# A graph network on one core: when the first places of a gather ring are given back, and how landings are reported

### What does this kernel compute?

```python
# x: 2500 x 256; src, dst: 40000 edges, dst sorted; edge_attr_128, edge_attr_64
def gat_conv(x, src, dst, W, a_s, a_d, b, heads, ch):
    h = (x @ W).reshape(-1, heads, ch)
    al_s = jnp.einsum('nhc,hc->nh', h, a_s)
    al_d = jnp.einsum('nhc,hc->nh', h, a_d)
    e = jax.nn.leaky_relu(al_s[src] + al_d[dst], NEG_SLOPE)
    m = jax.ops.segment_max(e, dst, num_segments=N)
    ex = jnp.exp(e - m[dst])
    denom = jax.ops.segment_sum(ex, dst, num_segments=N)
    alpha = ex / denom[dst]
    out = jax.ops.segment_sum(alpha[:, :, None] * h[src], dst, num_segments=N)
    return out.reshape(-1, heads * ch) + b
...
# layer 0: self loops are added to the edges
h1 = relu(gat_conv(layernorm_relu(x), ..., heads=4)); x = x + gat_conv(h1, ..., heads=1)
# layer 1, on h = layernorm_relu(x)
node_proj = h @ W_node + b_node
m1 = node_proj[src] * (dist @ W_dist + b_dist)
m2 = edge_h @ W_edge + b_edge
m = tanh(concatenate([m1, m2], axis=1) @ W_comb)
s = segment_sum(m, dst); x = x + s / norm(s)
```

### Which lines change?

Both layers: for the first 32 pairs the step at which the ring's place is given back is loaded by GpSimd from a table. The table holds, for each pair, the number of steps up to the pair's last one, made from the last destination of the pair's second tile during the set-up. Later pairs keep p + 20. Landings are reported by pair instead of by tile, still 24 tiles behind; both tiles of a pair count on one semaphore.

```diff
-LANDING = 32
-BEHIND = 24
+LANDING = 16
+BEHIND = 12
+EXACT = 32
...
+    k.release = k.sb("release", [1, EXACT], I32)
...
-    def report(self, pool, t):
-        pool.wait_ge(self.landing[t % LANDING], 16 * (t // LANDING + 1))
-        pool.sem_inc(self.landed, 1)
+    def report(self, pool, q):
+        pool.wait_ge(self.landing[q % LANDING], 32 * (q // LANDING + 1))
+        pool.sem_inc(self.landed, 2)
     def gather(self, k, pool, table_dram, t):
-        if t >= BEHIND:
-            self.report(pool, t - BEHIND)
+        if t % 2 == 0 and t // 2 >= BEHIND:
+            self.report(pool, t // 2 - BEHIND)
         pool.indirect_dma_start(self.ring[:, t % (2 * RING), :], None, table_dram,
                                 bass.IndirectOffsetOnAxis(ap=k.tile_src[:, t:t + 1], axis=0)
-                                ).then_inc(self.landing[t % LANDING], 16)
+                                ).then_inc(self.landing[t // 2 % LANDING], 16)
...
+        sp.wait_ge(after_ready, 1)
+        sp.dma_start(k.release[:, :].rearrange("a (p n) -> a p n", n=2), after_i[0:EXACT // 2, :]
+                     ).then_inc(k.release_in, 16)
...
         link(dve.tensor_tensor(key_f, key_i, pair_i, ALU.add))
+        dve.tensor_scalar(after_i, key_f, 1.0, None, ALU.add).then_inc(after_ready, 1)
...
             if t >= 2 * RING and t % 2 == 0:
-                pool.wait_ge(summed, t // 2 - RING + NT)
+                p = t // 2 - RING
+                if p < EXACT:
+                    last_step = pool.value_load(k.release[0:1, p:p + 1], min_val=1, max_val=STEPS)
+                    pool.wait_ge(summed, last_step)
+                else:
+                    pool.wait_ge(summed, p + NT)
             rows.gather(k, pool, table_dram, t)
-        for t in range(TILES - BEHIND, TILES):
-            rows.report(pool, t)
+        for q in range(PAIRS - BEHIND, PAIRS):
+            rows.report(pool, q)
...
+                pool.wait_ge(k.release_in, 16)
                 pool.wait_ge(k.zero_out, 64)
```

More of the change, by code:

```diff
@@ L293, in prepare_edges @@
     key_i = room.take(KEY_ROWS, [KEYS // 2], I32)
+    after_i = room.take(KEY_ROWS, [KEYS // 2], I32)
     key_f = room.take(KEY_ROWS, [KEYS // 2])
@@ L330, in prepare_edges @@
     dst_in = k.sem("dst_in")
+    after_ready = k.sem("after_ready")
+    k.release_in = k.sem("release_in")
     consts = k.sem("consts")
```

### Where does the old version spend its time?

One profiled execution on the slowest core, in us unless ns is written; L12 is line 12 of the kernel. 1 busy time (PEld: TensorE's weight loads), 2 busy tenths in 40 slices (PEclk: granted clock), 3 DMA queues, 4 the chain that ended last, 5 costly groups with the idle time before them and its releaser, 6 DMA issues. The chain is left out here.

```text
span 1524.3 us, 30684 instructions
## 1 busy us (share of the span) xinstructions
PE 1251.6 (82%) x7578; PEld 978.0 (64%) x7579; DVE 946.8 (62%) x2304; ACT 504.8 (33%) x1114; POOL 1041.1 (68%) x1087
## 2 busy tenths in 40 slices
PE   3693479998888787768899989985799999999995
PEld 2493367776666565746777777754566666766674
DVE  8798466765555575376444444567566666666666
ACT  2592234333333203023333333303333333333332
POOL 5477774777777735776577777760577777777755
PEclk9786699999999998679999999997799999999998
DMA  7535587887777623469788888842476677767742
GB/s 225 177 94 144 131 244 204 254 243 221 230 221 221 199 59 71 103 173 275 215 243 240 244 244 242 247 133 91 122 202 207 208 207 207 205 202 207 207 137 68
DMA packets 242861, 288.29 MB, mean 189 GB/s; under 512 B 77322, under 2 KB 216183, under 8 KB 242047
## 3 DMA queue, kind: packets, MB, share of 16 engines
q1 hardware_dynamic: 186873, 176.99, 37.8%
q0 software_dynamic: 43008, 105.58, 26.5%
q10 hardware_dynamic: 12906, 4.81, 1.5%
HBM read 212.98 MB, written 74.63 MB: 189 GB/s over the span
## 5 line engine op out<-in xcount | busy, mean ns | idle before, releaser
L1634 PE MATMUL bank<-ring,work 128*128 x1408 | 388.9, 403 | 64.3 <-issue 43.6
L1881 POOL DMA_INDIRECT ring<-node_dram,tile_src x314 | 298.7, 951 | 147.3 <-issue 89.0
L262 POOL DMA_INDIRECT ring<-atable_dram,tile_src x314 | 318.5, 1014 | 111.8 <-issue 91.4
L262 POOL DMA_INDIRECT ring<-btable_dram,tile_src x314 | 301.0, 958 | 109.3 <-issue 88.4
L1634 PEld LDWEIGHTS bank<-ring,work 128*128 128x128 f32 x1408 | 244.3, 192 | 139.7 <-issue 114.8
L1651 DVE TENSOR_TENSOR nodes<-bank,nodes 128x260 f32 (+1 forms) x352 | 149.4, 424 | 182.5 <-PE bank L1634 179.7
L1953 PE MATMUL bank<-ring,work 128*128 x704 | 197.0, 404 | 9.2 <-ACT ring L1899 3.8
L1992 DVE TENSOR_TENSOR work<-bank,ring 128x512 f32<-128x512 f32 x157 | 108.6, 692 | 121.6 <-PE bank L1939 121.6
L1953 PEld LDWEIGHTS bank<-ring,work 128*128 128x128 f32 x704 | 120.4, 190 | 85.6 <-issue 75.9
L1672 DVE TENSOR_TENSOR ring<-ring,step_ex (+1 forms) x157 | 113.0, 720 | 90.5 <-POOLq L256 90.5
L1939 PE MATMUL bank<-w_comb,work 128*128 128x256 f32 x628 | 163.5, 382 | 0.0
(11 more groups left out here) (259 smaller groups left out, 1813.9 us busy)
## 6 DMA issues: line engine op xcount, KB each, us to landing
ring<-parts_dram SPq DMA_DIRECT2D x157, 384.0 KB
parts_dram<-work SPq DMA_DIRECT2D x80, 384.0 KB
parts_dram<-hot SPq DMA_DIRECT2D x76, 384.0 KB, 3.4
x_nodes<-in_edge_attr_dram SPq DMA_DIRECT2D x40, 256.0 KB
hot<-in_edge_attr_dram SPq DMA_DIRECT2D x38, 256.0 KB
x_nodes<-in_edge_attr_dram SPq DMA_DIRECT2D x40, 128.0 KB
ring<-atable_dram,tile_src POOLq DMA_INDIRECT x314, 3.5
ring<-btable_dram,tile_src POOLq DMA_INDIRECT x314, 4.0
```

The lines of the kernel that those rows point to most:

```text
L262: pool.indirect_dma_start(self.ring[:, t % (2 * RING), :], None, table_dram, bass.IndirectOffsetOnAxis(ap=k.tile_src[:, t:t + 1], axis=0)) ...
L1634: last = pe.matmul(ps[b], onehot[:, s % MSGS, n, :], pair[:, n * cols:(n + 1) * cols], start=n == 0, stop=n == 1)
L1881: pool.indirect_dma_start(node[:, q % HELD, n, :], None, table_dram, bass.IndirectOffsetOnAxis(ap=k.tile_src[:, t:t + 1], axis=0)).then_in ...
```

### How long did it take before?

| | us |
|---|---|
| device time, median of 3 (1525.06 to 1526.38) | 1526.34 |
| profiled execution, device time | 1526.28 |
| its span, first to last instruction | 1524.3 |
| TensorE (PE) busy | 1251.6 (82%) |
| VectorE (DVE) busy | 946.8 (62%) |
| ScalarE (ACT) busy | 504.8 (33%) |
| GpSimd (POOL) busy | 1041.1 (68%) |
| gathers of layer a, first to last start | 91.7 to 549.1 |
| gathers of layer b, first to last start | 612.3 to 1024.9 |

### What did the forecast say?

GpSimd was taken to set the pace of the first layer's summing, TensorE's own work that of the second. 1526.3 - 15 (first layer) - 3 (second) + 0.5 (set-up transfer) gave about 1509 us, range 1502 to 1522.

### Did it help?

The edit saved 0.68% of the run time.

The changed kernel takes 1515.05 us (median of 6, 1513.23 to 1518.74) against 1525.7 us of the kernel before (median of 6): a ratio of 0.9932, 95% interval 0.9918 to 0.9946. It is faster by 10.7 us; the forecast said 17. The profiled execution has a span of 1512.8 us, 11.5 us less than before.

A forecast was written before the change was run, and what follows sets the result against it.

The forecast's parts named there:

- the 16.4 us should come off the end of this stage nearly whole: First attention layer's summing: GpSimd sets the pace, so removing its one long wait for TensorE saves 15 us.
- the old bound: First layer, from the 33rd reused place: GpSimd, further ahead, may meet the twenty-step wait once; 1 us taken off the gain.
- About 3 us: Second layer: wait of 13.71 us, but TensorE is held by its own work, so an earlier GpSimd gives back about this.
- Register loads: GpSimd's queue, 32 added per layer: expected to be hidden under the 0.95 us of a gather.
- the strongest way to the other side: GpSimd's loads not hidden, 0.6 us per pair with checks, 19 us per layer: about 1530 us; chance of slower 0.06.
- The transfer added in the set-up: Set-up: one more small transfer costs 0 to 1 us, entered in the sum as 0.5 us.
- Fewer reports give nothing: Landing reports in both layers: halving their number gains nothing, since semaphore waits and increments are hidden under a gather.

### Why was the prediction right in its direction and 6 us too large?

**The main cause.** In the first attention layer VectorE waits for GpSimd's landing reports through most of the stage (from 324 us on, the last gather being at 549 us), so GpSimd sets its end, and GpSimd stood still once, for 16.40 us, until TensorE had done twenty steps. With each pair's own last step as the condition this wait became 0.30 us. With the exact release in layer a alone the kernel took 1518.2 us (0.9949 of the kernel before, 0.9933 to 0.9965); with it in layer b alone 1524.2 us (0.9999, 0.9984 to 1.0015, against 1523.5 us of the kernel before on the same chip); with both 1515.05 us (0.9932, 0.9918 to 0.9946) and, measured again, 1515.27 us (0.9940, 0.9917 to 0.9963). The gain is layer a's, as forecast, and within the range of 1502 to 1522 us; but the forecast of 1509 us counted 5.5 us too much in layer a and 3 us too much in layer b. That it missed by 6 us and not by 8.5 is luck: in the profiled executions some 2.5 us of the gain are scatter ahead of layer a's first gather and between the layers.

**The mis-sized term: "the 16.4 us should come off the end of this stage nearly whole", put at 15 us.** Layer a's gathers, first to last, took 457.4 us before and 447.9 after: 9.5 us less. The forecast took the wait's 16.4 us, less some 1 us for the old bound further on. It counted the gathers after the wait as a chain of equal links and left out that their length depends on what VectorE does. After the wait's place the same gathers took 309.7 us in place of 303.9. Of these 5.8 us, 5.5 are longer gathers (239.6 us busy in place of 234.1), and 2.9 of those come from gathers 141 to 160 alone (21.99 in place of 19.10 us). The loss repeats: 309.5 to 310.4 us in three kernels with the exact release in layer a, 303.8 to 304.7 us in three without. A gather that begins 0.04 to 0.55 us into a weighting multiply of VectorE ends 0.81 to 0.83 us after that multiply, so it takes up to 1.47 us in place of 0.95. There were 25 of over 1.15 us before and 40 after, and all 65 keep to this. As long as TensorE is at its own pace, the multiplies fall at any time against the gathers; once VectorE waits for each landing, most multiplies begin within 0.02 us of a gather's start, and such a gather is not held. Here is that second state in the changed kernel, GpSimd first:

```profile
407.89 0.95 POOL L268 DMA_INDIRECT ring<-atable_dram,tile_src  x1 [0.30 <-issue]
```

```profile
407.90 0.72 DVE L1690 TENSOR_TENSOR ring<-ring,step_ex  x1 [1.14 <-POOLq L262]
```

The gather has begun 0.01 us ahead and takes 0.95 us. In the kernel before it is the multiply that begins 0.01 to 0.02 us ahead, 71 times from the 81st gather on (the one that had waited), and the gather takes 0.94 or 0.95 us all the same; it is the multiply that is a little longer there, VectorE's line first:

```profile
406.97 0.75 DVE L1672 TENSOR_TENSOR ring<-ring,step_ex  x1 [1.11 <-POOLq L256]
```

```profile
406.99 0.95 POOL L262 DMA_INDIRECT ring<-atable_dram,tile_src  x1 [0.30 <-issue]
```

Before, VectorE's waits for landings began at 324 us, and the slow gathers of this stretch ended at 319.56 us. After, GpSimd is some 16 us ahead and the summing takes longer to use up that lead: the waits began at 360 us and the slow gathers went on to 349.34 us. There are 15 of them in this stretch before and 30 after; ten more come near the stage's end in both kernels. An earlier GpSimd thus stays longer in the phase that slows it. That the multiply is the cause was tested by cutting it from 520 to 8 columns, which leaves out the weighting of nearly all of the rows: gathers of over 1.15 us fell from 25 to 4 in the kernel before and from 40 to 9 in the changed one, with the DMA engines as busy as ever (share 0.86 from 260 to 280 us), the kernels took 1511.0 and 1497.9 us, and the loss after the wait's place fell from 5.8 to 2.8 us. What was left is the comparison that makes the one-hot matrix, which holds gathers in the same way: it accounts for 2.4 of the 2.8 us. Both operations read two operands from SBUF. VectorE's accumulation reads one of its two from PSUM, and the 17 gathers of the two whole kernels that began 0.10 to 0.25 us into one in layer a, with no multiply or comparison running, took 0.94 or 0.95 us.

The Trainium skill, on the page "SBUF — State Buffer", section "SBUF: two separate sides", says that VectorE and GpSimd share one pair of SBUF ports as an exclusive lock, which goes to whichever operation starts first, for its whole length. It says that a VectorE operation with two SBUF inputs takes part in this only against a GpSimd operation that reads SBUF, and of the descriptors for GpSimd's transfers it says that they wait while VectorE runs an operation in a two-port mode. The gather's indices lie in SBUF, and the traces agree with a hold until the VectorE operation's end, with the 0.81 to 0.83 us from there to the gather's end; whether the gather waits to read its indices or to write its descriptors, no run here shows. The traces differ on who starts first: the 71 gathers begun 0.01 to 0.02 us behind a multiply were not held, and a multiply begun 0.01 us behind a gather took 0.72 us, against 0.69 us for one that no gather began beside, and was not held for the gather's 0.95 us.

**"About 3 us" for layer b.** Wrong: nothing. The reason given was the right one, that TensorE is held by its own work there. The step that failed was to count its 4.0 us of waits for landings as removable: they were 3.4 us after the change, 2.2 us in two runs that had the exact release in one layer only, layer a or layer b, and 1.4 us with the reports by pair alone, where the ring wait stood as before. So they do not hang on the ring wait. From first to last accumulation layer b took 349.7 us before and 350.5 after; with the release in layer a alone, and so a ring wait of 15.49 us in layer b, 349.7 us. What sets these small waits was not followed.

**The old bound from the 33rd place on, where GpSimd waits for step p + 20 again: 1 us.** It cost nothing in layer a (longest wait for TensorE 0.3 us) and 2.32 us of GpSimd's time in layer b, where that time is free.

**Register loads.** They were forecast to be hidden under the gathers; the strongest way to the other side was that they are not, at 0.6 us per pair, for about 1530 us. That did not come. The loads are in the trace, on GpSimd's queue in both layers (ns min/median/max, first and last start):

```profile
L1621 POOLq TENSOR_LOAD <-release x64: 283/292/972, 210.1 to 770.9; - x64
L1621 POOLq FUSED_REGOPS  x64: 147/147/181, 210.6 to 771.4; - x64
L1621 POOLq SEQ_ASSERT  x64: 18/18/28, 210.8 to 771.5; - x64
```

Together that is 457 ns at the medians, which is less than the 600 feared, and they run under the gather before: the gap to the next gather stays 0.30 us where they stand. The 5.8 us aren't theirs: 2.9 us of it arose in gathers 141 to 160, of which only the first four have a load in their stretch.

**The transfer added in the set-up, put at 0.5 us.** It cannot be seen: the first gather of layer a began at 91.7 us before and at 91.1 us after, and between 90.9 and 94.2 us over the eight profiled runs.

**Fewer reports give nothing.** Right: with the reports by pair alone the kernel took 1525.8 us, 1.0003 of before (0.9986 to 1.0021).

### What carries over to other kernels?

When an engine that sets the pace is freed of one long wait, don't subtract the wait: ask in which phase its next operations will now run, since their length may depend on how they fall against another engine's. For gathers issued by GpSimd, look in the timeline for VectorE operations with two SBUF operands that begin ahead of them, here by 0.04 us or more; those that begin within 0.02 us of the gather, or behind it, cost it nothing here. And a long wait of a feeding engine is worth nothing where its consumer is at its own pace: in layer b 13.71 us of waiting could be removed and bought nothing.

### What the hardware did that was not expected

A gather of 0.95 us becomes one of up to 1.47 us through a VectorE multiply of 0.69 us that began 0.04 us or more before it: what counts is the multiply's end, after which the gather needs 0.82 us more. The hold is one-sided here: VectorE's multiply took 0.71 to 0.74 us when the gather began with it or up to 0.02 us ahead, 0.74 or 0.75 us when the gather began 0.01 to 0.02 us behind, and 0.69 or 0.70 us when it began 0.3 us or more into a gather. And GpSimd's queue runs its semaphore waits, increments and 457 ns of register work under a running gather, so that the 0.30 us between two gathers did not change with any of them.
